# The last batch of a two-block attention kernel gets a program of its own

## The diff under test

Only what stands behind the loop changes, on all five engines. The last turn of the loop's work (first block of batch 7 beside the second block of batch 6) gets an order of its own, with banks that no other batch needs any more: scores and output transposes no longer share banks with the queries and the first block's output. x1 is made in two halves of 256 elements, one for each token tile, and transposed into two banks. The softmax weights of batch 6, POOL's work in the loop, are made by ACT and DVE. Of the normalised `xn`, chunk 0 is made by ACT and chunk 1 by DVE. For batch 7 itself, t, the values and the transposed weights are copied once out of PSUM as plain fp32 (`t_last`, `vp_last`, `at_last`, in buffers that are free by then); scores and weighted values are plain fp32 matmuls, two instructions where six passes stood. Logits, maxima, exponentials, sums, weights, transposes, weighted values, the final sum and the store run for each token tile apart; the last store is two DMAs of 128 KB. The weighted values of batch 6 move to a place behind batch 7's scores.

SP:

```diff
+            for t in range(TT):
+                sp.wait_ge(last_y_ready, t + 1)
+                sp.dma_start(out_dram[LAST, t * P:(t + 1) * P, :], y_last[:, t, :]).then_inc(stored, 16)
```

POOL:

```diff
-            batch(BATCHES - 1, True, False)
+            pool.wait_ge(x1_ready, BATCHES)
+            for t in range(TT):
+                last = pool.tensor_tensor(x1b_last[:, t, :], x1[:, t, :], bias_out[:, :], ALU.add)
+            last.then_inc(x1b_ready, 1)
+            inverse_root(1, LAST)
```

ACT, the coefficients and exponentials of batch 7 left out:

```diff
+            take_even(LAST, 1)
+            high_t(LAST - 1)
+            split_o(LAST, 1, [bank[0], None])
+            mask_kv(LAST, 0)
+            high_values(LAST - 1, 0)
+            high_values(LAST - 1, 1)
+            take_even(LAST, 0)
+            split_o(LAST, 0, [None, bank[3]])
+            exponentials(LAST - 1, 0)
+            exponentials(LAST - 1, 1)
+            act.wait_ge(sums_inverted, LAST)
+            for t in range(TT):
+                last = act.activation(attn[:, t, :], exp_col[:, t, :], ACT.Copy, scale=inv_sum[:, 1, t:t + 1])
+            last.then_inc(soft_step, 1)
...
+            act.activation(xn_hi[1][:, 0, :], xn[1][:, 0, :], ACT.Copy).then_inc(last_hi, 1)
+            split_attn(LAST - 1, bank[4])
+            act.wait_ge(last_t_ready, 1)
+            act.activation(t_last[:, 0, :], last_t_bank[0][:, 0:TOKENS], ACT.Identity, bias=c1[:, 0:1]).then_inc(last_t_taken, 1)
+            for t in range(TT):
+                act.wait_ge(vp_ready, TT * LAST + t + 1)
+                act.activation(vp_last[:, t, :], vp_banks[t][:, 0:DIM], ACT.Copy).then_inc(last_v_taken, 1)
```

DVE, from the output split of the first block on:

```diff
+            split_o(LAST, 1, [bank[0], None])
+            take_odd(LAST, 0)
+            logits(LAST - 1, 0, bank[0])
+            split_o(LAST, 0, [None, bank[3]])
+            logits(LAST - 1, 1, bank[0])
+            maxima(LAST - 1)
...
+            for t, done in ((0, x1_half), (1, x1_ready)):
+                dve.tensor_tensor(x1[:, t, :], last_y_bank[:, t * DIM:(t + 1) * DIM], x_res[:, t, :], ALU.add).then_inc(done, 1)
+            statistics(1, LAST, last_x_bank)
+            invert_sums(LAST - 1)
+            spread(1, LAST)
+            variance(1, LAST)
+            dve.wait_ge(soft_step, LAST)
+            for t in range(TT):
+                own = attn[:, t, t * P:(t + 1) * P]
+                last = dve.scalar_tensor_tensor(own, exp_row[:, t, :], inv_sum[:, 0, t:t + 1], own, ALU.mult, ALU.add)
+            last.then_inc(attn_ready, 1)
+            coefficients(1, LAST)
...
+            for t in range(TT):
+                dve.wait_ge(last_v_taken, t + 1)
+                dve.tensor_scalar(row_term[:, t:t + 1], vp_banks[t][:, DIM:DIM + 1], s0[:, :], None, ALU.add).then_inc(row_done, 1)
...
+            final_sum(LAST - 1, bank[5])
+            dve.wait_ge(x1b_ready, BATCHES)
+            for t in range(TT):
+                dve.wait_ge(last_pv_ready, t + 1)
+                dve.tensor_tensor(y_last[:, t, :], last_pv_bank[t][:, 0:DIM], x1b_last[:, t, :], ALU.add).then_inc(last_y_ready, 1)
```

PE:

```diff
+            queries(LAST, 1)
+            pe.wait_ge(q_taken, 2 * BATCHES)
+            project_t(LAST - 1)
+            transpose_output(LAST, 1, [bank[0], None])
+            key_value(LAST, 0)
+            project_values(LAST - 1, 0)
+            project_values(LAST - 1, 1)
+            queries(LAST, 0)
+            pe.wait_ge(o_lo_done, 2 * LAST + 1)
+            scores(LAST - 1, 0, bank[0])
+            scores(LAST - 1, 1, bank[0])
+            transpose_output(LAST, 0, [None, bank[3]])
+            project_out(LAST, 1, last_y_bank)
+            project_out(LAST, 0, last_y_bank)
...
+            group_mean(1, LAST)
+            group_variance(1, LAST)
+            transpose_weights(LAST - 1, bank[4])
...
+            def last_scores(t):
+
+                pe.wait_ge(last_t_taken, 2)
+                for c in range(CC):
+                    last = pe.matmul(last_s_bank[t][:, 0:TOKENS], t_last[:, c, t * P:(t + 1) * P], xn[1][:, c, :],
+                                     start=(c == 0), stop=(c == CC - 1))
+                last.then_inc(s_ready, 1)
+
+            for t in range(TT):
+                last_values(t)
+                last_scores(t)
+            weighted_values(LAST - 1, 0, bank[5])
+            weighted_values(LAST - 1, 1, bank[5])
+            for t in range(TT):
+                pe.wait_ge(last_weights_ready, t + 1)
...
+                last.then_inc(last_at_ready, 1)
+                pe.wait_ge(last_at_taken, t + 1)
...
+                for j in range(TT):
+                    last = pe.matmul(last_pv_bank[t][:, 0:DIM], at_last[:, t, j * P:(j + 1) * P], vp_last[:, j, :],
+                                     start=(j == 0), stop=(j == TT - 1))
+                last.then_inc(last_pv_ready, 1)
```

More of the change, by code:

```diff
@@ new lines, in _ @@
+            project_out(LAST, 0, last_y_bank)
+            pe.wait_ge(vp_lo_done, TT * LAST)
+            for t, done in ((0, x1_half), (1, x1_ready)):
+                pe.wait_ge(done, 1 if t == 0 else BATCHES)
+                for c in range(CC):
+                    last = pe.transpose(last_x_bank[c][:, c * TOKENS + t * P:c * TOKENS + (t + 1) * P], x1[:, t, c * P:(c + 1) * P], ident[:, :])
+            last.then_inc(xt_ready[1], 1)
+            group_mean(1, LAST)
+            group_variance(1, LAST)
@@ new lines, in _ @@
+            transpose_weights(LAST - 1, bank[4])
+            pe.wait_ge(logits_done, TT * LAST)
+            pe.wait_ge(last_split, 2)
+            pe.wait_ge(last_hi, 1)
+            for m in range(CC):
+                dst, cols = last_t_bank[m][:, m * TOKENS:(m + 1) * TOKENS], slice(m * P, (m + 1) * P)
+                pe.matmul(dst, g_hi[:, 1, cols], xn_hi[1][:, 1, :], start=True, stop=False)
+                pe.matmul(dst, g_lo[:, 1, cols], xn_hi[1][:, 1, :], start=False, stop=False)
+                pe.matmul(dst, g_hi[:, 0, cols], xn_hi[1][:, 0, :], start=False, stop=False)
+                pe.matmul(dst, g_lo[:, 0, cols], xn_hi[1][:, 0, :], start=False, stop=False)
+                if m == 0:
+                    pe.wait_ge(last_split, 4)
+                pe.matmul(dst, g_hi[:, 1, cols], xn_lo[1][:, 1, :], start=False, stop=False)
+                pe.matmul(dst, g_hi[:, 0, cols], xn_lo[1][:, 0, :], start=False, stop=True).then_inc(last_t_ready, 1)
@@ new lines, in last_values @@
+            def last_values(t):
+                product(vp_banks[t][:, 0:WIDE],
+                        [((xn_hi[1][:, c, t * P:(t + 1) * P], xn_lo[1][:, c, t * P:(t + 1) * P]),
+                          (wvo_hi[:, c, :], wvo_lo[:, c, :])) for c in range(CC)]).then_inc(vp_ready, 1)
+            def last_scores(t):
+                pe.wait_ge(last_t_taken, 2)
+                for c in range(CC):
+                    last = pe.matmul(last_s_bank[t][:, 0:TOKENS], t_last[:, c, t * P:(t + 1) * P], xn[1][:, c, :],
+                                     start=(c == 0), stop=(c == CC - 1))
+                last.then_inc(s_ready, 1)
```

156 lines of the change are left out of this document (91 added, 65 removed).

## The computation

```python
    def _self_attention(x, w_qkv, w_out, heads):
...
        qkv = x @ w_qkv
        q, k, v = jnp.split(qkv, 3, axis=-1)
...
        dots = jnp.einsum('bhie,bhje->bhij', q, k) * d ** (-0.5)
        out = jnp.einsum('bhij,bhje->bhie', dots, v)
        out = out.transpose(0, 2, 1, 3).reshape(b, t, d)
        return out @ w_out
...
    q = jnp.einsum('bhwd,ed->bhwe', x, Wq) + bq
...
    r_qk = jnp.einsum('bhwd,bhkd->bhwk', q, k) - gw[0] * _dist(w, x.dtype)
    r_attn = jax.nn.softmax(r_qk, axis=-1)
    r_out = jnp.einsum('bhwk,bhkd->bhwd', r_attn, v)
    c_qk = jnp.einsum('bhwd,bgwd->bwhg', q, k) - gw[0] * _dist(h, x.dtype)
...
    out = r_out + c_out
    return jnp.einsum('bhwd,ed->bhwe', out, Wo) + bo
...
x = x + _L0_conv_ref(_gn(x), L0_conv_w_qkv0, L0_conv_w_out0, L0_conv_w_qkv1, L0_conv_w_out1)
x = x + _L1_conv_ref(_gn(x), L1_conv_Wq, L1_conv_bq, L1_conv_Wk, L1_conv_bk, L1_conv_Wv, L1_conv_bv, L1_conv_Wo, L1_conv_bo, L1_conv_sigma)
```

## Baseline

| | us |
|---|---|
| three runs | 270.67, 270.90, 272.12 |
| median | 270.90 |
| the profiled execution | 270.76 |
| its span, first to last instruction | 268.7 |
| PE busy | 226.2 (84%) |
| DVE busy | 172.9 (64%) |
| ACT busy | 131.0 (49%) |

### Profiler output for the unedited kernel

One profiled execution on the slowest core, in us unless ns is written; L12 is line 12 of the kernel. 1 busy time (PEld: TensorE's weight loads), 2 busy tenths in 40 slices (PEclk: granted clock), 3 DMA queues, 4 the chain that ended last, 5 costly groups with the idle time before them and its releaser, 6 DMA issues.

```text
span 268.7 us, 8193 instructions
## 1 busy us (share of the span) xinstructions
PE 226.2 (84%) x3276; PEld 198.3 (74%) x3276; DVE 172.9 (64%) x497; ACT 131.0 (49%) x321; POOL 78.2 (29%) x103
## 2 busy tenths in 40 slices
PE   0668767969999899999999999999999998666614
PEld 0547655958897789898989898889898887555613
DVE  7689764147765866587568747874778465743441
ACT  2452153426664566366546565656556555521230
POOL 8170006020442244225421642063315330034000
PEclk9999996899999999999999999999999999985865
DMA  6902110023003210340033003300310131001001
GB/s 247 327 32 49 33 41 2 0 74 86 5 0 89 71 39 0 84 109 3 5 86 105 0 10 86 99 0 15 87 54 0 21 86 51 2 0 41 0 0 39
DMA packets 15966, 13.97 MB, mean 52 GB/s; under 512 B 3536, under 2 KB 15440, under 8 KB 15952
## 3 DMA queue, kind: packets, MB, share of 16 engines
q1 hardware_dynamic: 15136, 12.47, 17.5%
q10 hardware_dynamic: 816, 1.31, 1.3%
HBM read 7.47 MB, written 2.10 MB: 36 GB/s over the span
## 4 chain that ended last, share of the span: by engine, by line
PE 51%; issue 14%; DVE 12%; SPq 8%; POOL 7%; ACT 5%; DMA 1%; POOLq 0%; DVEq 0%
PE bank L777 39%; SPq L243 7%; POOL rstd L298 3%; PE bank L857 2%; PE bank L835 2%; PE bank L866 2%; DMA v_wide<-k_v 1%; PE bank L911 1%; DVE y_out L599 1%; DVE ident L507 1%; PE bank L784 1%; POOL x1b L317 1%; POOL xt_lo L289 1%; PE bank L794 1%; ACT xn L351 1%
## 5 line engine op out<-in xcount | busy, mean ns | idle before, releaser
L298 POOL TENSOR_TENSOR rstd<-var_eps,minus_half 128x2 f32<-128x2 f32 x16 | 11.2, 700 | 105.9 <-DVE var_eps L535 105.9
L359 ACT ACTIVATE k_v<-bank 128x512 f32<-128x512 f32 x32 | 19.1, 598 | 37.0 <-PE bank L777 36.4
L351 ACT ACTIVATE xn<-bank,nbias,rstd 128x256 f32<-128x256 f32 x32 | 16.3, 561 | 26.8 <-DVE nbias L540 26.8
L370 ACT ACTIVATE kv<-bank,head_scale 128x256 f32<-128x256 f32 x64 | 25.1, 480 | 7.8 <-PE bank L835 7.8
L289 POOL TENSOR_TENSOR xt_lo<-xn,xn_hi 128x256 fp32r<-128x256 f32 x16 | 21.7, 1382 | 16.9 <-DVE xn_hi L544 16.9
L835 PE MATMUL bank<-v_wide,k_v 64*32 64x128 f32 x1024 | 18.4, 273 | 5.3 <-issue 3.9
L552 DVE TENSOR_TENSOR kv<-bank,block_mask 128x512 f32<-128x512 f32 x32 | 20.6, 685 | 3.4 <-PE bank L835 3.2
L857 PE MATMUL bank<-kv,q 64*32 64x128 f32 x1024 | 18.9, 275 | 2.5 <-ACT kv L370 1.1
L571 DVE TENSOR_TENSOR o_lo<-bank,o_hi 128x256 fp32r<-128x256 f32 x32 | 14.9, 510 | 9.3 <-ACT o_hi L385 9.3
L835 PEld LDWEIGHTS bank<-v_wide,k_v 64*32 64x32 f32 x1024 | 14.4, 105 | 7.1 <-issue 6.9
L777 PE MATMUL bank<-wout_hi,o_hi 128*128 128x256 f32 x64 | 18.7, 292 | 0.9 <-DVE o_lo L571 0.9
(11 more groups left out here) (163 smaller groups left out, 708.2 us busy)
## 6 DMA issues: line engine op xcount, KB each, us to landing
v_wide<-k_v SPq DMA_DIRECT2D x128, 32.0 KB, 2.0
x_in<-in_x_dram SPq DMA_DIRECT2D x8, 256.0 KB, 2.8
x_res<-in_x_dram SPq DMA_DIRECT2D x8, 256.0 KB, 2.8
out_dram<-y_out SPq DMA_DIRECT2D x8, 256.0 KB, 2.2
wqkv_in<-in_L_conv_w_qkv_dram ACTq DMA_DIRECT2D x1, 768.0 KB, 5.1
wqkv_in<-in_L_conv_w_qkv_dram SPq DMA_DIRECT2D x1, 768.0 KB, 7.2
wout_in<-in_L_conv_w_out_dram SPq DMA_DIRECT2D x2, 256.0 KB, 8.9
wl<-in_L_conv_Wo_dram ACTq DMA_DIRECT2D x1, 256.0 KB, 7.4
```

Source lines behind the costliest of these rows:

```text
L298: pool.tensor_tensor(rstd[k][:, :], var_eps[k][:, :], minus_half[:, :], ALU.pow).then_inc(rstd_ready[k], 1)
L351: last = act.activation(xn[k][:, c, :], norm_bank[k][:, c * TOKENS:(c + 1) * TOKENS], ACT.Identity, bias=nbias[k][:, c:c + 1], scale=rstd[ ...
L359: act.activation(k_v[:, axis, t, :, :].rearrange("p i d -> p (i d)"), src[:, :], ACT.Copy).then_inc(kv_taken, 1)
L370: last = act.activation(kv[axis][:, 1, :, :, :, head // 2, own].rearrange("p t c s e -> p (t c s) e"), kv_bank[1][:, :].rearrange("p (a e) ...
```

## A guess before measuring

Behind the loop, one batch's chain of single steps hands over between engines, 28.6 us with half at the lower clock. Terms summed to -11.0 us: 270.76 to 259.7, range 257.4 to 262.7.

## Measured

The kernel now needs 3.9% less time.

The changed kernel takes 260.48 us by the median of four runs (259.39 to 261.21), the kernel before 270.78 in runs of the same comparison: a ratio of 0.961, with an interval from 0.956 to 0.966. A second comparison, with six runs, gave 0.967 [0.961, 0.974]. The forecast was 259.7, range 257.4 to 262.7.

The account below looks back on a forecast made before the run.

Parts of the forecast that it names:

- up to x1: Behind the loop to x1's end: second output transpose no longer waits for logits, x1 in halves; -1.4 us.
- x1 to the group means: The means' copy no longer waits for batch 6's weights, two transposes run beside x1's second half; -1.25 us.
- means to variance: Small variance product no longer stands behind six passes at the lower clock; -0.85 us.
- xn to the first product: xn's chunks split over ACT and DVE, PE starts on high parts, low parts lie under its passes; -1.7 us.
- first product to the logits: t copied under tile 0's values, then one tile's plain fp32 scores; saves t's low part on DVE; -1.7 us.
- logits to tile 1's weights: Tile 1's values, scores and one tile's softmax share, with tile 0 wholly beside it; 4.85 instead of 5.90, -1.05 us.
- weights to the last sum: One tile's transposes, copy, two products and 256-element sum, after tile 0's values; 3.25 instead of 6.18, -2.95 us.
- store: Last store has half the bytes as its own DMA; between 0 and -0.2, taken as -0.1 us.
- rival of code loading: Loading the new straight code behind the loop costs eight waits of 1.38 and eats 11 us; chance 0.02.
- No fall: PE's clock does not fall in its pause from 235.3 to 240.2; total 257.5 us, chance 0.06.
- No overlap: The two tiles run alone from the logits on, losing about 1.3 + 0.85; total 261.9 us, chance 0.06.
- The signs: Expected in the profile: clock 1.00 before tile 1's scores, exponentials within 0.2, batch 6's at_lo behind xn's low parts.

Follow-up runs that it names:

- after_again: The changed kernel unchanged, run again for a second profile; median 261.47 us, 0.967 of the kernel before.
- one_store: The changed kernel with one store of 256 KB for the last batch instead of two of 128 KB; median 260.86 us, 0.966 of the kernel before.
- tiles_together: The changed kernel with each of the last softmax's three handovers waiting for both token tiles; median 264.79 us, 0.981 of the kernel before.
- warm_before: The kernel before with 101 products into a free bank in the pauses of its last batch; median 267.97 us, ratio 0.993.
- pairs: The changed kernel with the last batch's weighted values as high and low parts again, six products per tile; median 262.59 us, 0.970 of the kernel before.

## Looking back

### Why the prediction was right, and where it was off

| term | forecast | measured |
|---|---|---|
| up to x1 | -1.4 | -1.31 |
| x1 to the group means | -1.25 | -1.19 |
| means to variance | -0.85 | -0.62 |
| variance to xn | 0 | +0.04 |
| xn to the first product | -1.7 | -1.59 |
| first product to the logits | -1.7 | -2.24 |
| logits to tile 1's weights | -1.05 | -1.05 |
| weights to the last sum | -2.95 | -2.95 |
| store | -0.1 | -0.39 |
| sum | -11.0 | -11.3 |

The sum held because the chain is one string of steps, each with a row, and both of its ends were read along the path. Part of its closeness is luck: two terms came out 0.54 and 0.29 better, five together 0.53 worse. The measured side is the first profile of the changed kernel against the one of before.

- *Up to x1* was thin, as said: the maxima end at 237.22 and x1 starts at 237.30. The term moves by itself: the idle time marked issue at that place was 1.20 on PE before (1.38 at the weight load) and lies between 0.44 and 1.07 in eleven profiles of the changed kernel and its variants. The rival of code loading named this place; no second such wait came, and whether loading is its cause no run shows.
- *Means to variance* lost 0.2, because the clock fell just ahead of the small product L883, 0.58 us instead of 0.38. In after_again it fell later, and the term was -0.82.
- *xn to the first product* had the right size for a wrong reason: 1.3 from the cut, about 0.3 from POOL's x1b, which I never looked at beside xn's low part. The row was in the trace.
- *First product to the logits* was the term mis-sized most. I let the clock come back three quarters through tile 0's scores; it came back before them, at the end of tile 0's values, near 247.6.
- *Logits to tile 1's weights* agrees to the hundredth by luck: half of 258.61 to 259.95 is 0.67 and not 0.75, and the parts then add up to 4.72, not 4.85.
- The stretches at 0.50 in the old chain, 10.1 and 9.2 us, are two thirds of the 28.6 and not half; no term used that.
- *Store*: I read it off landing times of other transfers, 2.0 to 2.2. The end of the last sum to the end of the span, 2.57, was the row to start from, and one_store shows the size to be worth 0.4.
- *The rivals' prices.* No fall: 2.2 said, 1.65 measured, since tile 0's scores, 0.6 of it, ran at 1.00 anyway. No overlap: 2.15 said; it is 2.9 at a held clock and 5.0 as it comes. The step that failed is that I priced waits and clock apart: the 3.7 us wait of tiles_together took the clock along, and what stood behind it took 6.1 us instead of 3.9.
- *The signs.* The clock was back at 1.00 before tile 1's scores, at_lo of batch 6 (244.32) stood behind xn's low parts, the last products ran at 1.00. The two tiles' exponentials did not follow within 0.2: ScalarE waited 0.60 for tile 1's maxima. TensorE's scores of tile 1 (its logits waited 0.21 for them) and VectorE's logits and maxima, 1.3 a tile, set the pace there and not the exponentials, which made no difference to the sum, since that went along tile 1's way.
- The profiled 261.21 and the forecast 259.7 differ by 1.5. The terms are 0.3 better than forecast, the start near 30 us 1.7 to 1.8 worse. No term stood for that start, and none could be read from one profile.

On the clock, the rows had priced the old chain at some 3.2 us, 1.2%; warm_before gave 3.76, or 3.4 without what x1's delay gave, 1.3 to 1.4% of 268.7. In the changed kernel it was 1.65 of 259.2, 0.6%. The Trainium skill (TensorE: Matmul & The Clock Gate, Part 1) puts the ramp under 1% of a typical kernel's span: the fall in the changed kernel's tail is within that, the falls in the tail of the kernel before are not.

### What to carry to other kernels

At the end of a pipelined loop, where one chain is left, write the last iteration as its own program: what is left over from the iteration before goes where it covers a wait and not where the loop had it, each tile gets its own way, and a free bank decides whether that is possible. Price a wait of TensorE with the clock that it may take along (2.2 us beside 2.9 in tiles_together), and compare stretches of profiles rather than whole runs when the start varies by more than the effect. Products into a free bank, as many as fit a pause, were a cheap way here both to measure the clock's part and to win it back (1.65 us).

### What the runs showed of the hardware

- 29 products that nothing reads kept the granted clock at 1.00 through a pause in which TensorE otherwise had 1.1, 0.8, 0.8 and 0.5 us with nothing to do. They delayed none of the steps: means at 2.24 behind x1's transposes with and without them.
- Without them the clock fell to 0.50 in that pause. In pairs it fell near 254.7, behind waits of 0.90 and 1.03; in the changed kernel, with 0.85 and 0.47 there, it stayed at 1.00.
- VectorE's subtraction of two SBUF operands took 1.09 beside a POOL addition that took 2.04; apart they took 0.69 and 1.42. The Trainium skill (Trainium Architecture — The Big Picture, What this means for kernel authors) says that VectorE and GpSimd contend for a shared port, which these rows agree with.
- The clock fell near 29 us in nine profiles and not in five, with the same instructions up to there, 1.92 against 1.11 for four records, and the 1.7 us stayed to the end of the run. Why it falls in the one and not in the other stays open.
